# Stores of Q and K moved behind a load of maxima, and two memory sets moved into the second group, in an eight-core transformer block

## The diff under test

In SyncE's program the last unit's stores of Q and K move from ahead of the first maxima of the second group (g + 1 = 1, j = 0) to behind them. On GpSimd the setting of buffer 3, with its wait for those stores, moves from the last diagonal tile of the first group (r = 10) to behind the second of the second group (r = 1), and the setting of buffer 4 from r = 5 to r = 9 of the second group.

```diff
@@ sp_step_b
         self.sp_load_maxima(sp, g, 1)
         if g == 0:
             self.sp_load_qk(sp, 2)
-            for t in range(2):
-                self.sp_store_qk(sp, UNITS - 1, t)
         if 0 < g < ALL_GROUPS - 2:
             self.sp_load_qk(sp, g + 2)
...
         if g + 1 < ALL_GROUPS:
             self.sp_load_maxima(sp, g + 1, 0)
+        if g == 0:
+            for t in range(2):
+                self.sp_store_qk(sp, UNITS - 1, t)
@@ pool_behind
             if r == 10:
                 self.pool_ones(pool, own, 1)
                 self.pool_spread_v(pool, 1)
-                pool.wait_ge(self.a.qk_stored, 128 * UNITS)
-                self.pool_rows(pool, own, 3)
-        if g == 1 and r == 5:
+        if g == 1 and r == 1:
+            pool.wait_ge(self.a.qk_stored, 128 * UNITS)
+            self.pool_rows(pool, own, 3)
+        if g == 1 and r == 9:
             self.pool_rows(pool, own, 4)
```

## What the kernel has to compute

```python
def ffn(h):                              # h: tokens x 256, 8 experts, 2 of them for a token
    probs = softmax(h @ Wg)
    top_vals, top_idx = top_k(probs, 2)
    gates = top_vals / sum(top_vals)
    return sum(gates * (h @ We[e] + be[e]) for e in top_idx)

def attn(h):                             # 16 heads of 16, S = 1024, causal
    Q, K, V = h @ Wq.T + bq, h @ Wk.T + bk, h @ Wv.T + bv
    Q, K = rope(Q), rope(K)
    weights = softmax(where(causal, Q @ K.T / 4, -1e9))
    return concat_heads(weights @ V) @ Wo.T + bo

x = x + 0.5 * ffn(layernorm(x))          # x: (16, 1024, 256), float32
x = x + attn(layernorm(x))
x = x + 0.5 * ffn(layernorm(x))
```

## Where the time went without the edit

| | before |
|---|---|
| time, median of 3 runs | 532.97 us (532.01 to 536.17) |
| time of the profiled execution | 532.36 us |
| its span, slowest core (3) | 530.6 us |
| spans of the cores | 525.0 to 530.6 us |
| TensorE busy | 498.1 us, 94% |
| VectorE busy | 415.9 us, 78% |
| ScalarE busy | 251.9 us, 47% |
| GpSimd busy | 190.7 us, 36% |
| granted TensorE clock, mean of the slowest core | 0.979 |

### Its profile

The page is one execution under the profiler, slowest core; times in us unless marked ns, Lnnn a source line. Parts: engine busy times, 40 slices in busy tenths (PEclk is TensorE's granted clock), DMA queues, the critical chain, the costliest instruction groups (busy, mean ns, idle before and its releaser), DMA issues.

```text
span 530.6 us, 9257 instructions; the slowest of 8 cores (525.0 to 530.6 us)
## 1 busy us (share of the span) xinstructions
PE 498.1 (94%) x3410; PEld 334.4 (63%) x3410; DVE 415.9 (78%) x910; ACT 251.9 (47%) x529; POOL 190.7 (36%) x256
## 2 busy tenths in 40 slices
PE   1889999999989998999999999999998899999996
PEld 1668888888866553454554545454454778788785
DVE  4798998898776996698989898987425898797864
ACT  3531452432422466587878788878567311212000
POOL 8322446083486963453131313131133032111111
PEclk9999999999999889799999999999899999999999
DMA  8810206137962857181926363615202201101010
GB/s 210 215 41 18 63 20 183 37 99 161 197 179 65 137 96 185 31 117 35 192 46 102 50 95 55 90 25 141 47 1 42 78 27 41 40 0 41 0 51 30
DMA packets 28892, 43.54 MB, mean 82 GB/s; under 512 B 4304, under 2 KB 20536, under 8 KB 28080
## 3 DMA queue, kind: packets, MB, share of 16 engines
q1 hardware_dynamic: 28464, 42.86, 37.2%
q0 software_dynamic: 384, 0.10, 0.1%
HBM read 25.58 MB, written 16.91 MB: 80 GB/s over the span
## 4 chain that ended last, share of the span: by engine, by line
PE 78%; DVE 8%; issue 4%; POOL 3%; DMA 3%; ACT 2%; SPq 1%; POOLq 0%; DVEq 0%
PE ps_upper L504 21%; PE ps_lower L504 16%; PE ps_upper L1426 13%; PE ps_upper L1407 11%; PE ps_lower L1384 7%; PE ps_lower L1391 2%; DMA Qop<-mT 2%; DVE mx L1270 2%; PE ps_upper L492 1%; PE ps_lower L492 1%; PE ps_lower L1506 1%; POOL part L925 1%; PE ps_lower L1364 1%; SPq L1133 1%; PE ps_lower L552 1%
## 5 line engine op out<-in xcount | busy, mean ns | idle before, releaser
L1270 DVE TENSOR_REDUCE mx<-ps_lower 128x2 f32<-128x1024 f32 (+3 forms) x160 | 172.4, 1115 | 36.7 <-PE ps_lower L1391 26.7
L1342 ACT ACTIVATE W<-ps_upper 128x512 f32<-128x512 f32 (+2 forms) x320 | 155.7, 561 | 50.4 <-PE ps_upper L1407 49.0
L1407 PE MATMUL ps_upper<-Qop,Kop 64*128 64x512 f32 (+2 forms) x384 | 93.5, 407 | 2.7 <-DMA Qop<-mT 2.1
L504 PE MATMUL ps_lower<-We,xTa 128*128 128x512 f32 x384 | 95.4, 403 | 0.0
L1384 PE MATMUL ps_lower<-Kop,Qop 64*128 64x512 f32 (+2 forms) x384 | 91.7, 420 | 3.8 <-DVE mx L1270 2.6
L1241 POOL TENSOR_SCALAR_AFFINE_SELECT W<-W 128x512 f32<-128x512 f32 x64 | 40.6, 635 | 147.3 <-ACT W L1342 147.2
L504 PE MATMUL ps_upper<-We,xTc 128*128 128x512 f32 x384 | 93.3, 399 | 0.0
L1426 PE MATMUL ps_upper<-W,V 128*32 128x512 f32 (+3 forms) x768 | 83.0, 512 | 0.9
L504 PEld LDWEIGHTS ps_lower<-We,xTa 128*128 128x128 f32 x384 | 72.7, 192 | 17.0 <-issue 0.2
L504 PEld LDWEIGHTS ps_upper<-We,xTc 128*128 128x128 f32 x384 | 71.6, 189 | 17.2 <-DVE oddc L655 0.3
L1407 PEld LDWEIGHTS ps_upper<-Qop,Kop 64*128 64x128 f32 x384 | 49.0, 189 | 46.9 <-ACT W L1342 37.9
(11 more groups left out here) (149 smaller groups left out, 578.4 us busy)
## 6 DMA issues: line engine op xcount, KB each, us to landing
q_split<-part SPq DMA_DIRECT2D x16, 256.0 KB, 3.1
k_split<-part SPq DMA_DIRECT2D x16, 256.0 KB, 3.9
Qop<-q_split SPq DMA_DIRECT2D x16, 256.0 KB, 6.4
Kop<-k_split SPq DMA_DIRECT2D x16, 256.0 KB, 8.1
rawE<-in_L_ffn_We_dram SPq DMA_DIRECT2D x8, 256.0 KB, 6.9
x<-acca SPq DMA_DIRECT2D x4, 512.0 KB, 4.1
v<-V SPq DMA_DIRECT2D x4, 512.0 KB, 6.0
Qop<-q_split SPq DMA_DIRECT2D x16, 128.0 KB, 7.0
```

The source lines that it names most:

```text
L504: ins = pe.matmul(out, stationary(a, k), moving(b, k), start=(n == 0), stop=(n == total - 1))
L1270: dve.tensor_reduce(out, scores, AX.X, ALU.max, negate=True).then_inc(s.maxed, 1)
L1342: act.activation(W, scores, ACT.Exp, scale=float(DK) ** -0.5).then_inc(s.exps, 1)
L1407: ins = pe.matmul(to, K[half_of(head), head % PAIRS, kt * P:(kt + 1) * P], Q[half_of(head), j, head % PAIRS, c:512], start=True, stop=True)
```

## Timing with the edit

The kernel now needs 0.5% less time.

| | before | after |
|---|---|---|
| time, median of 14 executions each | 533.32 us | 531.70 us |
| ratio after to before | | 0.995 (0.9928 to 0.9971) |
| time of the profiled execution | 532.36 us | 531.62 us |
| spans of its cores | 525.0 to 530.6 us | 524.6 to 529.9 us |
| mean of the eight spans | 528.5 us | 527.2 us |

The medians are of all executions and the ratio leaves disturbed ones out, so it is the ratio that counts: 0.5% of 533.3 us is 2.7 us, with an interval of 1.5 to 3.8 us. The forecast was 529.3 us, 3.7 us less than the 532.97 us that stood on record for the kernel before.

What follows compares the result with a forecast made beforehand. The prediction took TensorE, which stops once, as the bound: 532.97 - 1.7 (stop) - 3.2 (clock) + 1.4 (memory sets) = 529.4 us as written, forecast 529.3 us, range 526.0 to 532.6 us.

Steps and rivals of the forecast that it cites:

- The stores ahead of the maxima make the stop: Before the second group: its first maxima land late behind 2 MB of stores, and TensorE stops 1.7 us, which goes.
- The stores would be issued some 2.5 us later: SyncE's stores of Q and K, issued some 2.5 us later, should land by about 213 us, ahead of the memory sets.
- The low clock belongs to the stop: In the 6.5 us behind TensorE's stop the clock is 0.50; if the stop causes it, about 3.2 us comes back.
- The core that the prediction took as its witness for a short wait: Core 6: waits only 0.4 us for the same maxima, keeps clock 1.00, has the shortest span, 525.0 us.
- The clock's size, 3.2 us: Behind the stop before the second group: half of 6.5 us at granted clock 0.50, about 3.2 us, won back.
- The sets cost up to 1.4 us: Second group: two memory sets of 1.8 us make GpSimd's third select 1.4 us late; TensorE loses up to 1.4 us.
- The second pair, counted as nothing: Memory sets behind the second group's tenth row delay a select whose weighing comes three pieces into the next group; cost nothing.
- The way to the slower side: Late select stops TensorE, low clock costs 3.2 us, late stores some 4 more; about 537 us; over 1% slower: 0.04.
- its first step: Second group: the late select makes a new stop of TensorE, and its clock falls behind that for 3.2 us.

## Afterwards

### Why the prediction was right, and where its sum was off

The kernel became faster by 0.5% (ratio 0.995, 0.9928 to 0.9971) because the first maxima of the second group no longer queue behind 2 MB of stores of Q and K. That took away a stop of TensorE of 0.4 to 2.9 us, and with it the low clock that seven of the eight cores had behind the stop: the stretch from the first group's first sums to its second ones fell from 20.89 us in the mean of the cores to 17.03 us. The forecast was 529.3 us, 3.7 us less; 2.7 us were measured.

- **The stores ahead of the maxima make the stop: right.** Issued 1.1 to 2.5 us earlier, and with no store ahead of them, the maxima came in time on all cores. With the memory sets moved but the stores left in place, the stop stayed on six of eight cores at 1.35 to 3.1 us, and the kernel took 1.0025 of the time before (0.9998 to 1.0052): the whole gain is the stores' place. With the maxima held back instead and no store ahead, the load landed 1.79 us behind its last issue; behind the stores it took 9.27 us.
- **The stores would be issued some 2.5 us later: off, without harm.** They were issued 6.7 us later, because the maxima ahead of them were ready no sooner. GpSimd still found them done: it began the sets at 215.9 us, right behind the select, as forecast.
- **The low clock belongs to the stop: right.** In the changed kernel the granted clock in the 6.5 us behind the old stop is 1.00 on every core; it was 0.50, which is 1.2 GHz, on the slowest one. With a stop of 2.2 us put back through a wait for GpSimd, no DMA moved, the clock fell to between 0.50 and 0.74 on all eight cores and the stretch grew by 4.3 us, of which the stop itself is 2.2. The Trainium skill describes two states of the clock, 1.2 and 2.4 GHz, with activity as what lets TensorE out of the low one ("TensorE: Matmul & The Clock Gate", Part 1); the rows agree in that the same work ran at 1.00 without the stop. But not every stop does it. The core that the prediction took as its witness for a short wait, 0.4 us and full clock, stopped again for 1.38 us inside the same window, and its clock stayed at 1.00.
- **The clock's size, 3.2 us, was the term that was off.** The prediction took stop and clock from the slowest core of one execution, 1.7 and 3.2 us, together 4.9. That core's stretch did fall by 4.8 us, from 21.81 to 17.04. But only three of the eight cores had a clock of 0.50 to 0.59 behind the stop and lost 2.4 to 3.1 us by it; four had 0.74 to 0.76 and lost 1.6 to 1.7 us, and one kept its full clock. The mean of the eight is 3.86 us, with 1.8 us for the stop, about 1.9 us for the clock, and the rest the second stop of the core with the full clock. The slowest core changes from execution to execution (five different ones in 13 executions of the changed kernel), so the time can be expected to move with something nearer to the mean. The five kernels of the experiments bear that out: their mean span was 1.1, 1.6, 5.3, 0.7 and 6.6 us over that of the kernel before, their time 1.3, 1.0, 5.3, 1.2 and 6.3 us. With 3.9 in place of 4.9 the sum would have been 2.5 us less than before, beside 2.7 measured. The sum as written, 532.97 - 1.7 - 3.2 + 1.4, is 529.5 us and not 529.4, and the forecast was set at 529.3, so 0.2 us of the miss is arithmetic and rounding.
- **The sets cost up to 1.4 us: right.** TensorE waits 1.2 us for the third select on every core, and the stretch from the first group's second sums to the second group's first ones is 1.29 us longer. The second pair, counted as nothing, costs 0.15 us in the stretch behind that.
- **The way to the slower side did not come, but its first step exists.** In the kernel with the sets moved alone, one core kept its clock up to the wait for the select, 1.2 us long, and had a clock of 0.56 behind it; that stretch took 9.05 us in place of 7.48. In the changed kernel no core did this in the profiled execution.
- **What the prediction did not see** is how little room the sets have. With them two tiles later in GpSimd's program (behind the fourth tile), the wait for the select went, but the load of Q and K that waits for them was issued 3.8 us later, and the third group's maxima, behind it in SyncE's program, at least as much. All cores stopped for these, for 1.3 to 4.6 us, and the kernel took 1.0023 of the time before. The sets then also fell together with a small copy of VectorE, which took 1.6 us in place of 0.17, and TensorE waited 1.0 us for VectorE. With the sets behind the sixth tile the stop for the third group's maxima was 5.7 to 8.0 us and the time 1.0099. So the 1.3 us are what keeps such a stop from forming a group later.

What stays open is a wait further on, which no run here isolates. The slowest core of the changed kernel stopped for 2.0 us for the fourth group's maxima, whose last DMA, issued by 257.5 us, took 7.83 us to land. Its clock was 0.74 behind that, and the stretch took 23.1 us where cores without the wait had 19.6:

```profile
265.43 0.46 PE L1409 MATMUL ps_upper<-Qop,Kop 64*128 64x512 f32 x1 [1.98 <-DMA Qop<-mT]
```

The same core waits 0.6 us there in the kernel before, and the kernels of the experiments have such a wait on some of their cores. A load of V of 1 MB is issued just ahead of these maxima; that it is the cause was not tried. Open, too, is why some stops of 1 to 2 us lower the clock and others do not: behind a stop of 2.15 us, for the same maxima in another kernel, it stayed at 1.00.

### What to carry to other kernels

A small DMA that the bottleneck waits for must be judged by the bytes issued in front of it: four DMAs of 4 KB took 9.3 us behind 2 MB and 1.8 us without. Look at each such load in turn, for to free one by a late store or a late buffer can put another behind it. Where the clock falls behind a stop of TensorE, count the stop and, by the 21 cases here, 1.5 to 3.1 us more, whatever its length: a stop of 3.1 us lost 1.6 us by the clock, one of 1.35 us lost 3.1 us. Take the size from all cores and not from the slowest. And when work must move on a helper engine, ask who waits for it and what runs beside it, not only whether that engine is idle.

### What the runs showed of the hardware

A stop need not be long to lower TensorE's clock. Behind stops for the second group's first scores of 1.0 us and more (1.0 to 2.9 us before, 1.35 to 3.1 us with the sets moved alone, 2.2 us when put back) the window of 6.5 us had a granted clock of 0.50 to 0.76 on every core, 21 in all; behind 0.4 to 0.7 us it was 1.00 in each of eleven cases. Elsewhere the length did not decide. A wait of 1.2 us for a select was followed by 0.56 on one core and by no loss on 23 others, and the clock was 1.00 behind single stops of 1.27, 1.38, 1.42, 1.49, 1.52 and 2.15 us.

2 MB of stores beside a busy TensorE, at 257 GB/s on the core shown and 209 to 291 GB/s on the eight, left its clock at 1.00.

A small copy of VectorE can wait for a memory set of GpSimd. From 200 to 255 us the cast of the maxima took 0.17 or 0.18 us in all traces, except in nine cases, the eight cores with the sets behind the fourth tile and one core of the kernel before. There it started 0.2 to 0.3 us behind the start of a memory set of 1.81 us, ended with it, and took 1.5 to 1.6 us.
